# A two-layer graph network with experts: where TensorE does the second half of the weight products, and where the next tile's neighbour sum stands

### What is the reference?

```python
x = x + sage_two_layers(layernorm(x))      # mean over neighbours, two dense maps, relu, twice
x = x + experts(layernorm(x))              # product-key experts
x = x + gin(layernorm(x))                  # sum over neighbours, two dense maps
x = x + attention(layernorm(x))            # one of three head layouts, chosen by a router
# experts, for every node:
q = x @ w_q * (1.0 / np.sqrt(1.0 + BN_EPS))
sim = einsum('pbnhd,hkpd->pbnhk', q.reshape(b, n, 2, 8, 32).transpose(2, 0, 1, 3, 4), keys)
v0, i0 = top_k(sim[0], 16);  v1, i1 = top_k(sim[1], 16)
scores, pk = top_k(v0[..., :, None] + i0[..., None, :], 16)      # over 16 x 16 pairs
h = gelu(einsum('bnd,bnhkd->bnhk', q, weight_down[pk])) * softmax(scores)
out = einsum('bnhk,bnhkd->bnd', h, weight_up[pk])
```

### What does the change do?

Four things move; no operation is added or dropped.

1. On TensorE, `sage_sum(t + 1)` now stands ahead of the weight products of tile `t-2`.
2. The weight products are split in two calls. The upper half (`back_upper`) waits for the weights, the diagonals and the two semaphores of its output; the lower half (`back_lower`) alone waits for `tail`, and stands behind `front_rows`, that is between the transposes of the tile and its queries in the next step.
3. On ScalarE, `front(t)`, the copy of the transposes, stands ahead of `weights_S(t-2)`, the copy of the products.
4. On GpSimd, `coefficients` moves from the end of the step (ahead of `norm_low`) into the next step, behind `pair_scores` and ahead of `gelu_end`.

```diff
 # GpSimd, peer_step
                 if there(t - 2):
                     pair_scores(t - 2, 0)
                     pair_scores(t - 2, 1)
+                if there(t - 3):
+                    coefficients(t - 3)
+                if there(t - 2):
                     gelu_end(t - 2)
...
                     inv_std(2 * t, x1_dve, 3 * t + 3, x1_rstd, 0)
-                if there(t - 2):
-                    coefficients(t - 2)
                 if there(t - 3):
                     norm_low(t - 3, xA, ln3_act, ln3_done)
 # ScalarE, peer_step
                     norm_high(t - 3, xs, xA, ln3_act, ln3_pool, ln3_done)
+                if there(t):
+                    front(t)
                 if there(t - 2):
                     weights_S(t - 2)
-                if there(t):
-                    front(t)
 # TensorE
-            def back(t):
-
+            def back_half(e, rows_):
+                for h in range(HEADS):
+                    last = mm(psP[:, ROWS * e:ROWS * (e + 1)], rows_[0:ROWS, h, 0:HALF],
+                              diag[0:ROWS, h, :], start=h == 0, stop=h == HEADS - 1)
+                return last
+
+            def back_upper(t):
                 pe.wait_ge(p_weight, 2 * t + 2 + FREE)
                 pe.wait_ge(p_diag, t + 1 + FREE)
-                pe.wait_ge(p_tail, 2 * t + 2)
                 pe.wait_ge(b_pS, t + FREE)
                 pe.wait_ge(f_hidT, t + 1 + FREE)
-                for e, rows_ in enumerate((left, tail)):
-                    for h in range(HEADS):
-                        last = mm(...)
-                last.then_inc(b_p, 1)
+                back_half(0, left)
+
+            def back_lower(t):
+                pe.wait_ge(p_tail, 2 * t + 2)
+                back_half(1, tail).then_inc(b_p, 1)
...
                     sage_dense(t)
-                if there(t - 2):
-                    back(t - 2)
                 if more:
                     sage_sum(t + 1)
+                if there(t - 2):
+                    back_upper(t - 2)
...
                 if there(t):
                     front_rows(t)
+                if there(t - 2):
+                    back_lower(t - 2)
```

More of the change, by code:

```diff
@@ L1831, in front_hidden @@
                 to_cols(psHid.rearrange("p (c n) -> p c n", n=ROWS), wdT, colA).then_inc(f_hid, 1)
-            def back(t):
+            def back_half(e, rows_):
[4 more added lines that the diff above has]
+            def back_upper(t):
                 pe.wait_ge(p_weight, 2 * t + 2 + FREE)
                 pe.wait_ge(p_diag, t + 1 + FREE)
-                pe.wait_ge(p_tail, 2 * t + 2)
                 pe.wait_ge(b_pS, t + FREE)
                 pe.wait_ge(f_hidT, t + 1 + FREE)
-                for e, rows_ in enumerate((left, tail)):
-                    for h in range(HEADS):
-                        last = mm(psP[:, ROWS * e:ROWS * (e + 1)], rows_[0:ROWS, h, 0:HALF],
-                                  diag[0:ROWS, h, :], start=h == 0, stop=h == HEADS - 1)
-                last.then_inc(b_p, 1)
+                back_half(0, left)
+            def back_lower(t):
+                pe.wait_ge(p_tail, 2 * t + 2)
+                back_half(1, tail).then_inc(b_p, 1)
             def up(t):
```

### What did one profiled run look like?

How to read it: one execution, slowest core, us unless ns; L and a number is a source line. 1 busy time by engine, 2 the same in 40 slices (tenths; PEclk the granted TensorE clock), 3 DMA queues, 4 the chain that set the end, 5 groups by cost and what they waited for, 6 DMA issues and landing times.

```text
span 1032.2 us, 21553 instructions
## 1 busy us (share of the span) xinstructions
PE 971.6 (94%) x7340; PEld 702.6 (68%) x7340; DVE 666.7 (65%) x1954; ACT 452.0 (44%) x1034; POOL 212.2 (21%) x357
## 2 busy tenths in 40 slices
PE   4999998979999999897999889999999999999997
PEld 2555566657777777586878645547888888888885
DVE  6999662499999999990132354406676666766663
ACT  5545311144555555554211333315555555555552
POOL 3111000155666666774000000000000000000000
PEclk9999999999999999998999989999999999999999
DMA  5600100000000000210000053100000000000000
GB/s 141 170 2 1 51 12 1 12 12 12 11 10 10 10 10 11 94 67 2 2 1 2 1 156 67 41 10 1 2 10 11 10 10 0 10 10 10 10 0 20
DMA packets 23404, 26.29 MB, mean 25 GB/s; under 512 B 7751, under 2 KB 14151, under 8 KB 23345
## 3 DMA queue, kind: packets, MB, share of 16 engines
q1 hardware_dynamic: 23345, 25.48, 9.0%
HBM read 19.06 MB, written 2.56 MB: 21 GB/s over the span
## 4 chain that ended last, share of the span: by engine, by line
PE 67%; DVE 22%; issue 5%; ACT 3%; DMA 1%; POOL 1%; DVEq 1%; SPq 0%; POOLq 0%; ACTq 0%
PE ps L1765 11%; PE ps L2083 9%; PE ps L2066 8%; PE ps L1991 7%; DVE i L1389 5%; PE ps L2041 5%; PE ps L1772 4%; PE ps L2042 4%; PE ps L1785 4%; DVE work L1419 4%; DVE v L1387 4%; PE ps L1661 3%; DVE z L1417 3%; PE ps L1672 3%; DVE work L1391 2%
## 5 line engine op out<-in xcount | busy, mean ns | idle before, releaser
L1091 ACT ACTIVATE adj<-ps,nmax 125x226 f32<-125x226 f32 (+3 forms) x160 | 123.7, 779 | 103.6 <-DVE nmax L1554 89.6
L1554 DVE TENSOR_REDUCE nmax<-ps 125x1 f32<-125x1250 f32 x80 | 115.7, 1447 | 32.0 <-PE ps L2042 31.0
L2066 PEld LDWEIGHTS ps<-ident,adj 125*125 125x125 f32 x800 | 118.4, 187 | 17.7 <-issue 0.8
L2066 PE MATMUL ps<-ident,adj 125*125 125x125 f32 x800 | 128.1, 274 | 0.7 <-DVE regB L1570 0.3
L812 POOL COPY adj<-rinv 125x512 f32<-125x512 f32 x10 | 6.2, 616 | 426.9 <-DVE rinv L1592 426.9
L1765 PE MATMUL ps<-wD,colB 128*125 128x512 f32 x200 | 91.2, 599 | 1.7 <-DVE colB L1587 0.9
L2041 PE MATMUL ps<-adj,regA 128*125 128x512 f16 (+2 forms) x240 | 84.8, 353 | 1.3 <-ACT adj L1091 1.2
L2042 PE MATMUL ps<-adj,regA 128*125 128x512 f16 (+2 forms) x240 | 81.0, 338 | 0.0
L1765 PEld LDWEIGHTS ps<-wD,colB 128*125 128x125 f32 x200 | 36.1, 188 | 44.7 <-issue 44.7
L1389 DVE FIND_INDEX8 i<-v,work 125x8 uint32<-125x256 f32 x160 | 64.0, 419 | 0.0
L1387 DVE MAX8 v<-work 125x8 f32<-125x256 f32 x160 | 55.3, 412 | 10.6 <-ACT work L932 10.6
(11 more groups left out here) (267 smaller groups left out, 2115.7 us busy)
## 6 DMA issues: line engine op xcount, KB each, us to landing
xres<-in_x SPq DMA_DIRECT2D x10, 250.0 KB
out_x<-adj SPq DMA_DIRECT2D x10, 250.0 KB
adj<-adj SPq DMA_DIRECT2D x8, 208.5 KB, 4.1
regA<-in_x SPq DMA_DIRECT2D x1, 1500.0 KB
wA<-in_Wl0T SPq DMA_DIRECT2D x1, 1024.0 KB, 12.5
wB<-in_Wr0T SPq DMA_DIRECT2D x1, 1024.0 KB, 18.0
wC<-in_Wl1T SPq DMA_DIRECT2D x1, 1024.0 KB, 16.3
wD<-in_Wr1T SPq DMA_DIRECT2D x1, 1024.0 KB, 18.9
```

What stands on the lines that cost most here:

```text
L1091: nc.scalar.activation(probs[h % 2][:, lo:hi], psScore(h % 2)[:, lo:hi], ACT.Exp, bias=nmax[0:ROWS, h:h + 1], accum_out=psum_p[0:ROWS, i, ...
L1554: nc.vector.tensor_reduce(nmax[0:ROWS, h:h + 1], psScore(h % 2), X, ALU.max, negate=True).then_inc(a_max, 1)
L2066: last = tr(psTP[bank][:, ROWS * (k - lo):ROWS * (k - lo + 1)], probs[h % 2][:, ROWS * k:ROWS * (k + 1)], idr)
```

### How long did it take before?

| | |
|---|---|
| median of 3 runs | 1034.22 us (1033.82 to 1034.62) |
| the profiled execution itself | 1034.22 us |
| its span in the profile | 1032.2 us |
| PE busy | 971.6 us, 94% |
| DVE busy | 666.7 us, 65% |
| ACT busy | 452.0 us, 44% |
| POOL busy | 212.2 us, 21% |
| chain that ended last | PE 67%, DVE 22%, issue 5%, ACT 3% |

### What did the forecast say?

VectorE's top-k work was taken to bound the kernel until the drained steps, then ScalarE and TensorE. 1.82 (start) + 0.5 (clock) - 0.1 (stall) = 2.2 us, so 1034.2 - 2.2 = 1032.0; range 1029.8 to 1034.8.

### What happened to the run time?

The changed kernel takes 1030.97 us (median of six runs, 1030.3 to 1031.78); the kernel before, beside it, took 1034.28 (six runs, 1033.69 to 1035.13).

The account below looks back on a forecast made before the run.

Parts of the forecast that it names:

- The loop: Repeated steps: VectorE keeps setting 27.08 us, `b_p` comes with 2.7 us of cover, so a gain of 0.
- The fourth rival: In the loop `b_p` comes too late for VectorE's second pick stage; with 0.6 beyond cover, 1036.8 us; chance 0.07.
- the third: Rival at the loop's turn: GpSimd answers earlier, 0.28 in six steps, 1.7 more gained, 1030.3 us; chance 0.07.
- I take zero: ScalarE and GpSimd in the loop: waiting takes up the later copy and product; otherwise 0.72 us a step at most.
- Step 9: Last tile's front: TensorE idle 3.3 us, queries up to 2.9 late, VectorE stall 0 to 0.5, taken as 0.1.
- GpSimd at step 10: Steps 10 to 11: pair scores come earlier, so VectorE's pick stage starts 0.35 us earlier, between 0 and 0.52.
- The start of the last products: Last weight products: upper half needs only the diagonals, starting at 468.32 instead of 470.14, 1.82 us saved.
- The clock there: Under the last weight products: stop shrinks from 5.3 to 2.6 us, saving 0.3 to 2.0, taken as 0.5.
- the first rival: The clock stays up at the last products: gain 1.82 + 2.0 - 0.1 = 3.7, 1030.5 us; chance 0.20.
- Everything behind shifts with them: After the last products: copy, product, `up`, residual, normalisation and the stop of 2.57 hang on them and shift along.
- my forecast's 473.7: Sign at the last weight products: done by 473.7 instead of 476.0, having started at 468.3.
- The 540 us behind: The remaining 540 us of the kernel: claimed not touched by the change.

Follow-up runs that it names:

- e2: Changed kernel with GpSimd's coefficients put back where they were, the moves on TensorE and ScalarE kept; 1046.18 us, ratio 1.0123 to the kernel before.
- e5: Changed kernel, but the last upper half of the weight products waits for `tail` too; 1033.01 us, ratio 0.9987.
- e3: Changed kernel with the lower half ahead of the transposes in step 9 alone; 1029.71 us, ratio 0.9963.
- e1: Kernel before with GpSimd's move of `coefficients` alone; 1032.77 us, ratio 0.9993.
- e4: e3 with step 11's copy of the products inside `norm_high`, before its last multiplication and cast, and GpSimd's last coefficients ahead of `norm_low`; 1028.64 us, ratio 0.9958.
- e7: e1 with the wait for `tail` put between the halves of the weight products, nothing moved on TensorE; 1030.73 us, ratio 0.9965.
- e8: e7 with the last copy of the products and the last coefficients placed as in e4; 1029.76 us, ratio 0.9961.

### Why was the prediction right, and where not?

The direction and the main mechanism held, and the time came out 1.0 us under the forecast. Step by step:

**The loop: right to 0.2 us.** Steps of 27.03 us for 27.08, no wait for `colB`, and `b_p` early enough. The fourth rival, a late `b_p` under VectorE's pick stage, did not happen, and neither did the third: the stop at the turn is still the 0.47 put down to GpSimd.

**"I take zero" for ScalarE and GpSimd: the number right, the bound of little use.** I wrote that the later copy and product would be taken up by the idle time of the two engines, and would cost a step 0.72 us more at most without that. e2 shows that what hides them is also GpSimd's new order; with the old one a step is 1.5 to 2.5 us longer, as GpSimd does not just work 0.72 longer but holds the pair scores until the copy is there. The weak step is the price of lost cover: I counted the instruction's duration, not how long its engine would stand in front of the queue.

**Step 9: mechanism right, size missed.** TensorE stood idle for 3.70 us (I had 3.3), the clock fell, and VectorE stalled for 0.71, outside my 0 to 0.5 and far from the 0.1 I took. The failed term is the lateness of the queries, which I put at 2.9 at most: 1.2 for the lower half and 1.7 for a low stretch. They ended at 434.69 in place of 432.18, with the whole stage 1.10 earlier by then, so 3.6 late. The low stretch cost 2.7 and not 1.7: from the transposes to the end of the queries it is 8.75 us, and in the loop of the same kernel, at full clock, 6.01 (398.91 to 404.92). It covered the transposes (1.09 us for 0.65), the lower half (3.62 for 1.95) and the first of the queries (4.45 for 3.74). The lower half itself cost only 0.9 and not 1.2, as the wait of 0.67 for `colB` now lies under it. ScalarE's waits took up 1.7 of the 3.6; the copy came 1.87 late, my cover was 1.24, and 0.63 with the 0.1 between a copy and its reader is the 0.71. The 0.1 that I took rested on a second short wait of ScalarE that the earlier trace rows don't show; the trace has it (0.37 us, ahead of 437.02), and all these waits were used up: what failed is the size of the delay. How long the low stretch lasts there changes from one execution to another, as e5 shows, so 0.71 is one draw. e3 puts the lower half back, and the stall goes.

**GpSimd at step 10: right in kind, 0.56 for 0.35.** The pick stage lost all its waiting; GpSimd came to wait for VectorE instead of the other way round. Not foreseen: `row` on entering the loop, 0.24. Before, GpSimd's coefficients began at 236.73 (0.72 us) and VectorE's `row` at 236.96 took 0.77; with GpSimd idle there (changed kernel and e1) it takes 0.53.

**The start of the last products: the mechanism right, the number near by luck.** Predicted 1.82 less 0.1 for the stall, so 1.72; measured 2.39 less the 0.64 from before the change acts, 1.75. It comes out so near because misses cancel: 0.46 more from `row`, the loop and step 9, 0.21 more from the picks, 0.71 less from the stall. Another 0.07 is the smaller gap behind the diagonals. e5 confirms this place as the main one.

**The clock there: the term that was mis-sized.** I took 0.5 of a possible 2.0, since stops of 2.23 and 2.57 had been followed by slow work. The stop was 2.31 and the clock stayed at 1.00: 2.03 gained, as in the first rival. The Trainium skill, page "TensorE: Matmul & The Clock Gate", section "HAM oscillation — how this bites in real kernels", has waits of some 3 to 5 us behind which the work restarts at the lower clock. The runs agree for the long stops ahead of these products (5.26, 3.78 and 3.62 us) and for the 3.70 of step 9. For the shorter ones the runs show both: 2.30 us was followed by 3.81 us of products in four profiles (the change with 2.31, e4, e7, e8) and by 5.38 in e3. The first rival's reason was that the same stop can cost or not cost, and e3 shows one stop with both outcomes. That fits the Trainium skill's section "What's actually happening" on that page, which has the activity monitor run free of the kernel's start. What the clock did in the executions without a profile can be read in part from their mean granted clocks: e7 (mean of its six 0.9902) lies above e1 (ten, 0.9884), which differs from it by the one wait, so the clock usually gains when the last stop is shorter. But the six executions of the change have 0.9872, no more than the kernel before (0.9875 and 0.9874 in the two sets), while e3, which only takes the long stop of step 9 away, has 0.9905. So in the change the stop of 3.70 us costs about what the last products gain; 0.003 of 1030 us is, by an estimate, 3 us of TensorE's work. Not all such work is on the path, and these means don't say where the clock was low, so how much of the median gain is the clock's stays open.

**"Everything behind shifts with them": wrong by 1.0.** I treated the chain behind the products as hanging on them alone. ScalarE's copy also stands behind `norm_high(8)` on its own engine, whose cast ended at 473.6 before and stood 2.4 us clear of the products' end; once these end at 471.56, the cast, which ends at 472.68, is the later of the two. At my forecast's 473.7 it would not have shown; in the first rival it was missing, whose 3.7 should have been 2.7. The question "what is late next" was asked for TensorE and VectorE and not for the engine that takes the result. e4 and e8 show it by taking the cast out of the way.

**The 540 us behind: not untouched.** The low stretch of 3.4 us at 491.5 did not come in the changed kernel's profile. Of that 0.6 us reached the span, and 0.2 came from a shorter stop; I had left both out: a shift changes which later work meets the lower clock. That can go either way, and I hadn't put it into the sum or the range.

Taken together, with the gains of the span: 1.75 at the products' start as forecast, and 1.8 of clock less copy where I had 0.5. The other 0.6 of the span lies before the change acts, and the time outside the span went 0.8 the other way; the medians differ by 3.3. The largest miss in this sum is the clock under the last products, 2.03 for 0.5; that the median came out only 1.0 under the forecast is owed to misses of both signs.

### What carries over to other kernels?

When work is split so that a part needs less, ask separately what the early part gains and what the late part holds up: here one wait moved between two halves, plus GpSimd's move, gave all of the gain that can be told, while the reordering around it added nothing to it and, without GpSimd's move, cost 12.4 us. Price a lost cover by how long the waiting engine would stand before the queue behind it, not by the instruction's own duration. And where a result comes earlier, look at the engine that takes it up next: what stands ahead of that instruction in its own row is the next limit, and it was worth a microsecond that the medians alone would not have shown.

### What did the runs show of the hardware?

The length of these stops of TensorE, 1.4 to 2.3 us, does not decide the clock behind them. Ahead of the last transposes, 1.42 us was followed by 3.83 us of queries and 1.43 us in e1 by 5.46; 1.91 in e3 by 3.84, and 1.92 in e4 by 5.46, where e3 and e4 are the same program up to there. It is 1.6 us each time. The first sum of the stage stands behind the same stop in all kernels and before anything that they change: it took 6.21 us in the kernel before and in the change, and 4.59 in e1:

```profile
170.13 4.59 PE L1717 MATMUL ps<-adj,regB 125*128 125x125 f16 x80 [2.24 <-DVE regB L1327]
```

So the row of 2.23 us that the prediction counted as a cost was itself one of two outcomes. The longest stops of this stage were not seen to end both ways: behind 3.62 to 5.26 us, seven times in six profiles, the work was slow each time. Ahead of the last products four of the five stops of 2.3 us were followed by fast work, and none of the five of 3.6 us and more. A forecast of a few microseconds should carry such a stop as a chance, not as a term.

VectorE's `row` took 0.77 us beside GpSimd's product and 0.53 without. The Trainium skill, page "SBUF — State Buffer", section "Who interferes with whom", has VectorE share a pair of memory ports with GpSimd and, in the modes that take both, the later instruction blocked in full until the first is done; `tensor_scalar` is among the operations that it lists for this. The trace agrees that there is a loss, of 0.24 us. `row` ended at 237.73; with the whole 0.53 behind GpSimd's end at 236.73 + 0.72 = 237.45 it would have ended at 237.98. No run here shows whether `row` ran in such a mode, or whether a part of its 0.53 can pass while it is blocked.
